# One block for a state-space scan and its feed-forward part, with the roots on GpSimd and the residual's scaling on ScalarE

### What is the reference?

```python
# end of the scan
y = y * rsqrt(mean(y*y) + eps) * inner_norm_w     # one root for each token
out = (y * silu(z)) @ out_proj_w.T
h = h + (layernorm(h) + out)                      # residual of the scan
# feed-forward part, per token
def linear_bit(x, w, g):
    x = g * x * rsqrt(mean(x*x) + eps)            # one root
    scale = 127 / clip(max(abs(x)), 1e-4)
    xq = round(x * scale) / scale
    return xq @ ternary(w).T
x = layernorm(h)                                  # one more root
hid = silu(linear_bit(x, w1, g1)) * linear_bit(x, w2, g2)   # width 2048
h = h + linear_bit(hid, w3, g3)
```

### Which lines change?

The mixer and the feed-forward part share one block, so no engine waits for the others between them; each waits instead for the scan's semaphores that its buffers need (`scan_finished`). All feed-forward slots are written out. The roots go to GpSimd: those of the inner norm in three batches (tiles 0 to 3, 4 to 11, 12 to 15), those of the layer norm in three, and that of the hidden values in each slot, as chains of 13, 13 and 11 dependent instructions. The multiplication of the residual sum by the root goes from GpSimd to ScalarE, the addition stays on GpSimd, and tiles 0 to 3 are handled one slot earlier in the scan.

```diff
+def pool_rsqrt(pool, sem, n, y, v, t, steps=3):
+    def link(ins):
+        nonlocal n
+        n += 1
+        ins.then_inc(sem, 1)
+        pool.wait_ge(sem, n)
+    link(pool.tensor_scalar(y.bitcast(I32), v.bitcast(I32), -0.5, RSQRT_GUESS, ALU.mult, ALU.add))
+    for _ in range(steps):
+        link(pool.tensor_tensor(t, y, y, ALU.mult))
+        link(pool.tensor_tensor(t, t, v, ALU.mult))
+        link(pool.tensor_scalar(t, t, -0.5, 1.5, ALU.mult, ALU.add))
+        link(pool.tensor_tensor(y, y, t, ALU.mult))
...
-    return newton_rsqrt(dve, sem, n + 3, k["rn"][:, at], v[:, at], k["tmp"][:, at])
+    return n + 3
+def times_root(act, k, t):
+    act.wait_ge(k["r_root"], ROOT_STEPS * (1 if t < 4 else 2 if t < 12 else 3))
+    act.wait_ge(k["acc_done"], TILES * (GROUPS - 1) + t + 1)
+    act.activation(k["acc"][:, t, :], k["acc"][:, t, :], ACT.Identity, scale=k["r"][:, t:t + 1]).then_inc(k["scaled"], 1)
+def add_residual(pool, k, t):
+    pool.wait_ge(k["resid_in"][t // 4], 16)
+    pool.wait_ge(k["scaled"], t + 1)
+    pool.tensor_tensor(k["acc"][:, t, :], k["acc"][:, t, :],
+                       k["resid"][:, t, :] if t < 8 else k["late_resid"][:, t - 8, :], ALU.add).then_inc(k["h1_done"], 1)
+def square_roots(pool, k, batch):
+    at = (slice(0, 4), slice(4, 12), slice(12, TILES))[batch]
+    pool.wait_ge(k["tail"], batch + 1)
+    pool_rsqrt(pool, k["r_root"], ROOT_STEPS * batch, k["r"][:, at], k["v"][:, at], k["tmp"][:, at])
+def norm_roots(pool, k, batch):
+    at = (slice(0, 4), slice(4, 8), slice(8, TILES))[batch]
+    pool.wait_ge(k["ln_step"], (11, 22, 41)[batch])
+    pool_rsqrt(pool, k["ln_root"], ROOT_STEPS * batch, k["rn"][:, at], k["w"][:, at], k["tmp"][:, at])
...
-        block = ctx.enter_context(nc.Block())
+        block = k["block"]
...
-                if g == LAST and s == 12:
-                    pe.wait_ge(mean_step, 4 * 3)
-                    square_sums(0, 10)
+                if g == LAST and s in (12, 14, 15):
+                    if s == 12:
+                        pe.wait_ge(mean_step, 4 * 3)
+                        square_sums(0, 4).then_inc(y_summed, 1)
+                    elif s == 14:
+                        pe.wait_ge(tail, 1)
+                        square_sums(4, 8)
+                    else:
+                        square_sums(8, 12).then_inc(y_summed, 1)
             def square_sums(first, last):
                 wait(pe, sqa_done, 16, LAST, last)
                 for t in range(first, last):
                     ins = pe.matmul(p_mean[:, t:t + 1], k["y_acc"][:, t * P:(t + 1) * P], k["one_col"][:, :],
                                     start=True, stop=True)
-                ins.then_inc(y_summed, 1)
+                return ins
             groups(body)
-            pe.wait_ge(tail, 1)
-            square_sums(10, TILES)
+            pe.wait_ge(tail, 2)
+            square_sums(12, TILES).then_inc(y_summed, 1)
...
+            for t in range(4, 8):
+                times_root(act, k, t)
...
-                    mean_square(slice(0, 10))
-                    dve.wait_ge(tail, 1)
-                    newton_rsqrt(dve, tail, 1, k["r"][:, 0:10], k["v"][:, 0:10], k["tmp"][:, 0:10])
+                    mean_square(slice(0, 4))
...
-                if s == 15:
+                if s == 14:
                     for t in range(2):
                         statistics(t)
-                if s == 16:
+                if s == 15:
                     for t in range(2, 4):
                         statistics(t)
                     dve.wait_ge(k["ln_step"], 4)
                     layer_norm(dve, k, k["ln_step"], 4, range(4), 0)
+                if s == 16:
+                    dve.wait_ge(y_summed, 2)
+                    mean_square(slice(4, 12))
...
-                    dve.wait_ge(y_summed, 2)
-                    mean_square(slice(10, TILES))
+                    dve.wait_ge(y_summed, 3)
+                    mean_square(slice(12, TILES))
...
-                if g == LAST and s in (14, 15):
-                    pool.wait_ge(k["resid_in"][0], 16)
-                    for t in range(2 * (s - 14), 2 * (s - 14) + 2):
-                        pool.wait_ge(scaled, t + 1)
-                        pool.tensor_tensor(k["acc"][:, t, :], k["acc"][:, t, :], k["resid"][:, t, :], ALU.add
-                                           ).then_inc(k["h1_done"], 1)
+                if g == LAST and s == 12:
+                    square_roots(pool, k, 0)
+                if g == LAST and s in (13, 14):
+                    for t in range(2 * (s - 13), 2 * (s - 13) + 2):
+                        add_residual(pool, k, t)
+                if g == LAST and s == 15:
+                    norm_roots(pool, k, 0)
...
-            for t in range(6):
+            for t in range(TILES + 3):
                 body((0, t))
-            with eng.Fori(3, TILES // 2 - 1) as g:
-                for t in range(2):
-                    body((g, t))
-            for t in range(TILES - 2, TILES + 3):
-                body((0, t))
-        block = ctx.enter_context(nc.Block())
+        def scan_finished(eng):
+            for name in ("acc_done", "sqa_done", "glo_done", "ghi_done"):
+                eng.wait_ge(k[name], TILES * GROUPS)
+        block = k["block"]
         @block.sync
         def _(sp):
+            sp.wait_ge(k["cdec_done"], TILES * GROUPS)
+            sp.wait_ge(k["m_done"], TILES * GROUPS)
+            sp.wait_ge(k["s_done"], (TILES - BATCH) * GROUPS)
...
+                if t[1] in (0, 1):
+                    for late in range(8 + 4 * t[1], 12 + 4 * t[1]):
+                        times_root(act, k, late)
+            scan_finished(act)
             slots(act, body)
...
-            def residuals(first, last):
-                pool.wait_ge(resid_in[first // 4], 16)
-                for t in range(first, last):
-                    pool.tensor_scalar(h1[:, t, :], h1[:, t, :], k["r"][:, t:t + 1], None, ALU.mult).then_inc(scaled, 1)
-                for t in range(first, last):
-                    pool.wait_ge(scaled, t - 3)
-                    src = k["resid"][:, t, :] if t < 8 else late_resid[:, t - 8, :]
-                    pool.tensor_tensor(h1[:, t, :], h1[:, t, :], src, ALU.add).then_inc(h1_done, 1)
-            residuals(4, 8)
+            def hidden_root(t):
+                n = ROOT3_STEPS * t[1]
+                def link(ins):
+                    nonlocal n
+                    n += 1
+                    ins.then_inc(root3_step, 1)
+                    pool.wait_ge(root3_step, n)
+                rb = rb3[:, t[1] % 2:t[1] % 2 + 1]
+                wait(pool, hss_done, 1, t, 1)
+                wait(pool, hid_step, HIDDEN_STEPS, t, -HIDDEN_STEPS)
+                link(pool.tensor_scalar(ms3[:, :], hss[:, t[1] % 2:t[1] % 2 + 1], 1.0 / HIDDEN, EPS_BIT, ALU.mult, ALU.add))
+                link(pool.tensor_scalar(rb.bitcast(I32), ms3[:, :].bitcast(I32), -0.5, RSQRT_GUESS, ALU.mult, ALU.add))
+                for _ in range(3):
+                    link(pool.tensor_scalar(t3[:, :], rb, rb, None, ALU.mult))
+                    link(pool.tensor_scalar(t3[:, :], t3[:, :], -0.5, ms3[:, 0:1], ALU.mult, ALU.mult))
+                    link(pool.tensor_scalar(rb, t3[:, :], 1.5, rb, ALU.add, ALU.mult))
+            square_roots(pool, k, 1)
+            for t in range(4, 8):
+                add_residual(pool, k, t)
+            scan_finished(pool)
             pool.wait_ge(g3_loaded, 16)
             def body(t):
+                if t[1] == 5:
+                    norm_roots(pool, k, 2)
+                if exists(tile(t, -1)):
+                    hidden_root(tile(t, -1))
                 if not exists(t):
                     return
-                if isinstance(t[0], int) and 1 <= t[1] <= 4:
-                    if t[1] > 1:
-                        pool.wait_ge(roots, 11)
-                    residuals(6 + 2 * t[1], 8 + 2 * t[1])
                 for n in range(NQ):
                     at = slice(n * DIM, (n + 1) * DIM)
                     wait(pool, h_done, NQ, t, n + 1)
                     wait(pool, q3_done, 1, t, -1)
                     pool.tensor_tensor(u3[:, t[1] % 2, at], h[:, t[1] % 2, at], g3[:, at], ALU.mult
                                        ).then_inc(u3_ready, 1)
+                if t[1] == 0:
+                    square_roots(pool, k, 2)
+                if t[1] == 1:
+                    norm_roots(pool, k, 1)
+                if t[1] < 4:
+                    for late in range(8 + 2 * t[1], 10 + 2 * t[1]):
+                        add_residual(pool, k, late)
             slots(pool, body)
...
-                if body_no == 1:
-                    newton_rsqrt(dve, roots, 0, k["r"][:, 10:], k["v"][:, 10:], k["tmp"][:, 10:])
-                tiles = ((4, 5, 6, 7), (), (8, 9), (10, 11), (12, 13), (14, 15))[body_no]
+                tiles = ((4, 5, 6, 7), (8, 9), (10, 11), (12, 13), (14, 15))[body_no]
                 for t in tiles:
                     statistics(t)
```

(78 more changed lines are left out.)

### What did one profiled run look like?

How to read it: one execution, slowest core, us unless ns; L and a number is a source line. 1 busy time by engine, 2 the same in 40 slices (tenths; PEclk the granted TensorE clock), 3 DMA queues, 4 the chain that set the end, 5 groups by cost and what they waited for, 6 DMA issues and landing times. The chain is left out here.

```text
span 1580.7 us, 29601 instructions
## 1 busy us (share of the span) xinstructions
PE 1447.8 (92%) x8726; PEld 1050.5 (66%) x8726; DVE 1295.1 (82%) x2800; ACT 1184.2 (75%) x2904; POOL 582.4 (37%) x669
## 2 busy tenths in 40 slices
PE   6765799999999999999999999999999996598997
PEld 2553677777777777777777777777777774244443
DVE  7433698898988988888888889889889887798886
ACT  2444998788788788887887887877878874477886
POOL 6330223333333333333333333333333334784442
PEclk9986999999999999999999999999999997799999
DMA  4136653444343443444344344343443427100000
GB/s 140 40 91 232 206 170 118 122 120 128 112 136 118 125 121 125 120 122 129 110 131 120 126 126 113 126 123 118 124 125 117 128 88 267 76 15 21 20 20 34
DMA packets 101078, 181.92 MB, mean 115 GB/s; under 512 B 16080, under 2 KB 25296, under 8 KB 99216
## 3 DMA queue, kind: packets, MB, share of 16 engines
q1 hardware_dynamic: 99648, 175.94, 35.7%
q0 software_dynamic: 1280, 4.20, 0.9%
HBM read 164.50 MB, written 15.60 MB: 114 GB/s over the span
## 5 line engine op out<-in xcount | busy, mean ns | idle before, releaser
L870 PE MATMUL p_proj<-x_hi,wi_hi 128*128 128x512 f32 x768 | 237.8, 431 | 30.6 <-DVE conv L1244 17.2
L1015 ACT ACTIVATE m_t<-cum_row,cum_col 128x128 f32<-128x128 f32 x764 | 242.9, 391 | 15.4 <-DMA cum_row<-cum_scratch 8.4
L1335 POOL TENSOR_TENSOR g_lo<-gate,g_hi 128x256 fp32r<-128x256 f32 x192 | 146.7, 764 | 220.6 <-issue 126.4
L1240 DVE SCALAR_TENSOR_TENSOR conv<-p_proj,half,conv 128x511 f32<-128x511 f32 (+2 forms) x288 | 214.7, 746 | 6.8
L870 PE MATMUL p_proj<-x_lo,wi_hi 128*128 128x512 f32 x768 | 209.6, 395 | 0.0
L870 PE MATMUL p_proj<-x_hi,wi_lo 128*128 128x512 f32 x768 | 208.2, 393 | 0.0
L870 PEld LDWEIGHTS p_proj<-x_hi,wi_hi 128*128 128x128 f32 x768 | 138.5, 190 | 71.2 <-DVE conv L1244 24.0
L1351 POOL TENSOR_TENSOR h_dec<-h_next,e_row 128x256 f32<-128x256 f32 x95 | 84.1, 885 | 275.8 <-DVE h_next L1291 275.8
L1284 DVE TENSOR_TENSOR c_dec<-e_row,c_t 128x512 f32<-128x512 f32 x190 | 131.4, 692 | 63.4 <-DMA e_row<-ecum_scratch 62.8
L1330 POOL TENSOR_TENSOR y_acc<-y_acc,sq 128x256 f32<-128x256 f32 x178 | 131.7, 740 | 107.9 <-ACT sq L1040 101.0
L870 PEld LDWEIGHTS p_proj<-x_lo,wi_hi 128*128 128x128 f32 x768 | 145.3, 189 | 34.0
(11 more groups left out here) (212 smaller groups left out, 2950.8 us busy)
## 6 DMA issues: line engine op xcount, KB each, us to landing
cum_row<-cum_scratch SPq DMA_DIRECT2D x191, 256.0 KB, 3.2
e_row<-ecum_scratch SPq DMA_DIRECT2D x190, 256.0 KB, 3.5
stage<-in_w_in SPq DMA_DIRECT2D x48, 256.0 KB, 3.7
acc<-in_w_ffn SPq DMA_DIRECT2D x12, 1024.0 KB, 7.8
stage<-in_w_ffn SPq DMA_DIRECT2D x48, 256.0 KB, 4.3
stage<-in_w_out SPq DMA_DIRECT2D x24, 256.0 KB, 3.7
tern_scratch<-piece SPq DMA_DIRECT2D x46, 128.0 KB, 1.8
tern<-tern_scratch SPq DMA_DIRECT2D x11, 512.0 KB, 11.6
```

The costliest lines, as they stand in the source:

```text
L870: last = pe.matmul(out, w[c], x[c], start=(p == 0 and c == 0 and not begun), stop=(p == len(passes) - 1 and c == len(w) - 1 and not more))
L1015: ins = act.activation(m_t[:, (s + 1) % 2, h, :], cum_of(g, s + 1)[:, h, :], ACT.Relu, scale=-1.0, bias=cum_col[:, at, h:h + 1])
L1240: dve.scalar_tensor_tensor(out=cv[:, back:], in0=p_proj[j % 2][:, 0:SEQ - back], scalar=half[:, 6 * j + tap:6 * j + tap + 1], in1=cv[:, ba ...
L1335: pool.tensor_tensor(g_lo[:, (s - 1) % 2, :, :], gate[:, :, :], g_hi[:, (s - 1) % 2, :, :], ALU.subtract).then_inc(glo_done, 1)
```

### How fast was the old version?

| | |
|---|---|
| time, median of 3 (lowest to highest) | 1585.08 us (1584.32 to 1586.48) |
| the profiled execution's own time | 1582.46 us |
| its span in the trace | 1580.7 us |
| granted TensorE clock, mean | 0.972 |
| busy: TensorE, VectorE, ScalarE, GpSimd | 1447.8, 1295.1, 1184.2, 582.4 us |
| feed-forward block, first matmul to the end of the span | 1341.97 to 1580.7 us |

### What was expected?

It took TensorE as nearly full in the scan and steady feed-forward slots, but not where the change acts. Gains of 3 + 8 + 4 + 2.5 + 3 + 1.5 = 22 us, less 4 us, gave 1567 us, range 1555 to 1583.

### Faster or slower?

Run time stayed within half a per cent, down by 0.38%.

The changed kernel takes 1581.14 us (median of 8, 1579.61 to 1582.53); the kernel before, run beside it, 1586.65 us (8 runs). The ratio is 0.9962, interval [0.9948, 0.9976]: about 6 us faster, where 18 were forecast.

What follows compares the result with a forecast made beforehand.

Steps and rivals of the forecast that it cites:

- The border of the blocks: Between scan and feed-forward part: without the engines' meeting TensorE starts when ScalarE's last input copy ends, about 3 us gained.
- The first slot: First feed-forward slot: GpSimd loses the scalings and VectorE the eleven-instruction root chain, 8 us taken back.
- 4 us more by tile 3: Slots after the first: VectorE loses about 2.6 us of small instructions in each, 4 us more gained by tile 3.
- The layer norm of tiles 8 to 15: Ahead of tile 6: this layer norm loses a root chain of about 2.5 us, gaining 2.5 us.
- Steady slots: Nine steady feed-forward slots: ScalarE's wait of 0.39 us for VectorE's scale goes, 3 us gained.
- The end: Kernel's end: ScalarE's last quantisation waits 1.17 us for VectorE's scale; 1.5 us gained.
- The deduction of 4 us: Taken off for eight more ScalarE scalings in the first two slots and slower GpSimd root chains at the scan's end.
- The way to the other side: Small GpSimd instructions wait for VectorE ones, overfilling GpSimd in 16 slots and the scan's end: about 1592 us; slower 0.10.

### Why the forecast had the direction right and three times the size

The change made the kernel 6 us faster (ratio to the kernel before 0.9962, interval [0.9948, 0.9976]), and 18 us were forecast; the measured 1581.1 us lies just inside the stated range of 1555 to 1583. **The cause of the gain is two moves together: the layer norm's root chains left VectorE, and the scalings of the residual sum left GpSimd, to which these and the other roots went. Neither move without the other made the kernel faster.** With the layer norm's and the hidden values' roots put back on VectorE it took 1.0016 of the kernel before, 8.6 us more than the changed kernel; with the scalings of tiles 4 to 15 alone put back on GpSimd it took 0.9995, 5.2 us more. With the hidden values' root alone put back it took 0.9969, so nearly all of the first price is the layer norm's, 7.5 us (uncertain by 2.5; the 5.2 by 2.8). The two prices add to more than the net 6 us because each move makes up what the other costs:

- The scalings on ScalarE cost time there. Tile 1 to 8 (counted from first product to first product) took 99.3 us in the kernel before, 107.6 with the scalings on ScalarE and the layer norm's and hidden values' roots on VectorE (the single block and the inner norm's roots as in the changed kernel), and 102.8 in the changed kernel.
- The roots on GpSimd leave it little room for the scalings. With both on GpSimd the same stretch took 108.7 us, and VectorE waited for the hidden values' root, once 2.57 us, which it did in no other trace there.

In its trace the changed kernel gains most in the first slot. There VectorE made the product that TensorE's third part of tile 1 waits for, with these waits (in brackets) in the kernel before, the changed kernel, the one with the layer norm's root of tiles 4 to 7 back on VectorE, the one with all roots of the layer norm and hidden values back, and the one with the scalings back on GpSimd:

```profile
1369.19 5.95 PE L1503 MATMUL p_w<-tern,q_t 128*128 128x512 bf16 x16 [12.45 <-DVE ff_h L1724]
1363.85 6.16 PE L1568 MATMUL p_w<-tern,q_t 128*128 128x512 bf16 x16 [4.53 <-DVE ff_h L1800]
1369.41 6.39 PE L1568 MATMUL p_w<-tern,q_t 128*128 128x512 bf16 x16 [8.70 <-DVE ff_h L1800]
1366.35 5.96 PE L1557 MATMUL p_w<-tern,q_t 128*128 128x512 bf16 x16 [8.86 <-DVE ff_h L1776]
1363.62 5.13 PE L1566 MATMUL p_w<-tern,q_t 128*128 128x512 bf16 x16 [6.37 <-DVE ff_h L1804]
```

Of the 7.9 us by which the wait fell, the one root chain is 4.2 and the scalings are 1.8; the other 1.9 are not assigned.

The forecast's steps, one by one:

- **The border of the blocks, 3 us: wrong.** It took the wait of TensorE for the meeting of the engines as the price. TensorE did start sooner, 1.17 us after the start of ScalarE's last copy instead of 4.20 us, but the next wait was already there: two PSUM buffers, and the first Silu on ScalarE. In front of it stood four scalings (2.55 us), a quantisation that waited 2.10 us for a VectorE chain of 3.60 us beside GpSimd's additions, and a table load of 1.28 us. The first product came 46.4 us behind a fixed point in the scan, in the kernel before 44.7. With two blocks again the kernel took 0.9944 of the kernel before, so the times show no gain from the single block. At the scan's end TensorE waited 3.83 us for GpSimd's `g_lo`, behind the first layer-norm root. With that root on VectorE TensorE waited 4.19 us for VectorE's `acc` instead, and the time (0.9955) does not tell the two apart.
- **The first slot, 8 us: right in size, at 8.5 us (22.0 to 13.5 us from tile 0 to tile 1), and in its two causes,** as the waits above show, though 1.7 us of it only make up for the later first product of tile 0.
- **4 us more by tile 3, from VectorE's lighter slots: wrong in sign.** Tile 1 to 3 grew from 30.0 to 33.7 us. The forecast counted instructions that left VectorE, but ScalarE was next in turn: its chain of Square, quantisations and Silu now held 2.54 us of scalings in each of slots 0 and 1. Without these scalings tile 1 to 3 took 29.9 us. In slots 2 and 3 ScalarE waited 1.82 us for VectorE's scale, in the kernel before 0.92. With GpSimd's additions of tiles 8 to 15 cut to one column both waits were gone and tile 2 to 3 took 14.4 us instead of 16.7; that kernel took 0.9944 of the kernel before, which the times do not tell from the changed one.
- **The layer norm of tiles 8 to 15, 2.5 us: mis-sized, 1.2 us** (16.3 to 15.1 us from tile 5 to 6, while tile 4 to 5 grew from 12.5 to 13.3). GpSimd did its 13 root instructions from 1421.95 to 1425.54 and then the eleven of the hidden root until 1430.28, so that its products ran until 1435.31, beside VectorE's scale chain, and ScalarE waited 2.79 us.
- **Steady slots, 3 us: mis-sized, about 2 us.** The wait of 0.39 us went, and a slot fell from 12.73 to 12.43 us, 1.8 us from tile 8 to 14. With the hidden root back on VectorE, but written-out slots, it was 12.55 us, so less than half of it is the root's.
- **The end, 1.5 us, from a wait of 1.17: right in the chain, lost in the time.** The last quantisation came 7.5 us behind the last product instead of 8.5. The down projection of tile 14 took 4.96 us instead of 3.61, and the granted clock from 1540 on was 0.95 instead of 1.00; from tile 14 to the end it took 37.4 us instead of 36.7. TensorE had waited 2.04 us just before in both kernels. In seven of the eight variants of the changed kernel that were run that projection was slow as well (4.4 to 5.3 us), with the scalings back on GpSimd it took 3.61; why, these traces do not say.
- **The deduction of 4 us: too small.** The eight late scalings on ScalarE alone took that (left out, 0.9937, 4.0 us, uncertain by 3.7), and the border's loss of 1.7 us and the waits of slots 2 and 3 came on top.

The step with the largest error was the hidden values' root: it carried most of the terms of 4, 3 and 1.5 us, and put back alone it cost 1.1 us, within the uncertainty of 3 us.

The way to the other side, that each small GpSimd instruction would wait for a VectorE one, did not come: GpSimd's chain ran at 0.28 us an instruction, or 0.37 us where it reads a scalar from a pointer, with a stall of 0.5 us or less here and there. The stall goes the other way. Beside GpSimd's additions VectorE's 128x2 instructions took 1.16, 1.18 and 1.12 us instead of about 0.2, but the reciprocal between them 0.15 us. The Trainium skill, in GPSIMD Engine Reference, section Key points, says that GpSimd shares its SBUF interfaces with VectorE and contends with VectorE instructions in a 2-port mode or with two SBUF inputs. The trace agrees as far as it goes: the multiplications of 128x2 and the two-input product stall, the reciprocal and the reductions (1.21 us with or without) do not; which mode an instruction ran in the profile does not show.

What stays open: neither the move of the inner norm's roots nor that of the layer norm's last root (tiles 8 to 15) was tried by itself, nor the order in which ScalarE scales and quantises at the border. The differences between one and two blocks and between full and cut additions, 2.9 us each, and those of 1 us are within the intervals. The traces of the kernel before and after differ by 3.0 us and so place only half of the 6.

### What carries over to other kernels?

Price a step by the product that TensorE waits for: ask what stands ahead of that product on each engine in turn, and which engine is next once the first is relieved. A short dependent chain on 128x4 values can be worth 4 us where it stands in front of that product beside a busy GpSimd, and almost nothing, as the hidden root here, where the engine has slack behind it. Where ScalarE closes the loop, work given to it costs most of its length: 2.54 us of scalings left out shortened their slot by 2.2 us. And when a change moves work both onto and off an engine, put each move back by itself: here each was worth nothing without the other.

### What did the runs show of the hardware that was not expected?

VectorE's stall beside GpSimd hits single short instructions for most of a GpSimd instruction: 1.12 to 1.18 us each while GpSimd's additions of 128x512 took 1.27 us. Multiplications of 128x1 were not hit: 0.20 and 0.21 us beside GpSimd's products, where two instructions on 128x2 took 1.18 us each. A chain of eleven dependent VectorE instructions took 4.13 us instead of the 2.2 us it took in the scan's last slots, with the two stalls in its first two instructions. Three Newton steps on GpSimd, in 13 instructions, took 3.6 us. TensorE's first matmuls behind some waits ran at twice the duration: in the changed kernel 3.57 us for 8 instead of 1.89 behind waits of 4.53 and 3.28 us, with a granted clock of 0.50, the lower of its two levels (1.2 instead of 2.4 GHz). The length of the wait alone does not decide it: behind 3.43 us in the changed kernel 16 matmuls took 3.61 us, at a granted clock of 1.00, and behind 2.37 us in the kernel without the late scalings 5.30 us, at 0.66.
